# A gathered row block seeded into PSUM by ScalarE before two accumulating products

### What is the reference?

```python
hi = h[ei]
hj = h[ej]
x = jnp.concatenate((hi, hj, d2), axis=-1)
msg = jax.nn.silu(x @ mW1 + mb1)
msg = _layer_norm(msg, ln_g, ln_b)
msg = jax.nn.silu(msg @ mW2 + mb2)
agg = jax.ops.segment_sum(msg, ei, num_segments=h.shape[0])
```

### What does the change do?

ScalarE copies the gathered rows of group n-1 into ps_pre, right after the dst_row operation of the turn. The two products of TensorE no longer start a new accumulation but add to what lies there, and ScalarE's SiLU reads ps_pre and writes the rows. VectorE's sum is gone; its bn_stats now waits for the bn_aggr of the group before. Ahead of the loop TensorE writes each of the two ps_pre banks once with a product over all 512 columns.

```diff
@@ -982,7 +982,8 @@
         onehot_turned = sem("onehot_turned")
         onehot_t_ready = sem("onehot_t_ready")
         a_gathered = sem("a_gathered")
-        pre_ready = sem("pre_ready")
+        bits_set = sem("bits_set")
+        seeded = sem("seeded")
         silu_ready = sem("silu_ready")
         tile_stats = sem("tile_stats")
         stats_ready = sem("stats_ready")
@@ -1055,11 +1056,17 @@
                                      ).then_inc(dst_ready, 1)
 
             place_rows(0, 0)
+            act.wait_ge(bits_set, 2)
 
             def step(j, r, live):
                 n = RING * j + r
                 if live(-1):
                     place_rows(n + 1, (r + 1) % RING)
+                if live(1):
+                    g, q = n - 1, (r - 1) % RING
+                    act.wait_ge(b_landed[q], 32 * (j + (r >= 1)))
+                    nc.scalar.activation(ps_pre[q % 2][:], rows[q][:].rearrange("p i f -> p (i f)"), ACT.Copy
+                                         ).then_inc(seeded, 1)
                 if live(4):
 
                     g, q = n - 4, (r - 4) % RING
@@ -1091,14 +1098,18 @@
                                          ).then_inc(hi_ready, 1)
                 if live(1):
                     g, x = n - 1, rows[(r - 1) % RING]
-                    act.wait_ge(pre_ready, g + 1)
-                    nc.scalar.activation(x[:], x[:], ACT.Silu).then_inc(silu_ready, 1)
+                    act.wait_ge(a_gathered, g + 1)
+                    nc.scalar.activation(x[:].rearrange("p i f -> p (i f)"), ps_pre[(r - 1) % 2][:], ACT.Silu
+                                         ).then_inc(silu_ready, 1)
 
             pipeline(act, step, 6)
 
         @block.tensor
         def _(pe):
             pe.wait_ge(table_in, 16)
+            for k in range(2):
+                pe.matmul(ps_pre[k][:], w2_hi[:, 0, 0:P], w2_hi[:].rearrange("p c n -> p (c n)"), start=True, stop=True
+                          ).then_inc(bits_set, 1)
 
             def step(j, r, live):
                 n = RING * j + r
@@ -1109,15 +1120,14 @@
 
                     g, k = n - 1, (r - 1) % 2
                     pe.wait_ge(onehot_t_ready, g + 1)
-                    if live(1 + 2):
-
-                        pe.wait_ge(pre_ready, g - 1)
+                    pe.wait_ge(seeded, g + 1)
                     for i in range(2):
                         pre = ps_pre[k][:, i * D:(i + 1) * D]
                         pe.matmul(pre, onehot_t[:, k, i, :], a_hi[:, ds(b[i], 1), :].rearrange("p o f -> p (o f)"),
-                                  start=True, stop=False)
+                                  start=False, stop=False, skip_group_check=True)
                         mm = pe.matmul(pre, onehot_t[:, k, i, :],
-                                       a_lo[:, ds(b[i], 1), :].rearrange("p o f -> p (o f)"), start=False, stop=True)
+                                       a_lo[:, ds(b[i], 1), :].rearrange("p o f -> p (o f)"), start=False, stop=True,
+                                       skip_group_check=True)
                     mm.then_inc(a_gathered, 1)
                 if live(0):
                     pe.wait_ge(onehot_ready, n + 1)
@@ -1210,6 +1220,9 @@
                 if live(2):
                     g, q = n - 2, (r - 2) % RING
                     dve.wait_ge(silu_ready, g + 1)
+                    if live(3):
+
+                        dve.wait_ge(stats_ready, g)
                     for i in range(2):
                         nc.vector.bn_stats(st6[:, i, :], rows[q][:, i, :]).then_inc(tile_stats, 1)
                 if live(7):
@@ -1231,13 +1244,6 @@
                     for i in range(2):
                         ag = nc.vector.bn_aggr(mv[:, q, i, :], st6[:, i, :])
                     ag.then_inc(stats_ready, 1)
-                if live(1):
-                    g, q = n - 1, (r - 1) % RING
-                    dve.wait_ge(a_gathered, g + 1)
-
-                    dve.wait_ge(b_landed[q], 32 * (j + (r >= 1)))
-                    x = rows[q][:].rearrange("p i f -> p (i f)")
-                    nc.vector.tensor_tensor(x, x, ps_pre[q % 2][:], ALU.add).then_inc(pre_ready, 1)
 
             pipeline(dve, step, 7, turns=1)
```

### What does the profiler show before the change?

One profiled execution on the slowest core, in us unless ns is written; L12 is line 12 of the kernel. 1 busy time (PEld: TensorE's weight loads), 2 busy tenths in 40 slices (PEclk: granted clock), 3 DMA queues, 4 the chain that ended last, 5 costly groups with the idle time before them and its releaser, 6 DMA issues. The chain is left out here.

```text
span 2660.1 us, 63199 instructions
## 1 busy us (share of the span) xinstructions
PE 2021.8 (76%) x14160; PEld 1862.6 (70%) x14161; DVE 2100.5 (79%) x6765; ACT 1692.5 (64%) x3817; POOL 1766.6 (66%) x2247
## 2 busy tenths in 40 slices
PE   0000595008999999999999999999999969819990
PEld 0000484007999999999999999999999857719980
DVE  9995474028999999999999999999999837746766
ACT  5440121027888888888888888888888835518870
POOL 0007777737887878878878878788788714765660
PEclk9999998558999999999999999999999989959995
DMA  5000243012222222222222222222222354534548
GB/s 162 0 0 9 72 145 95 6 37 73 73 73 72 71 71 73 73 71 71 73 71 73 72 70 73 71 73 72 70 74 72 69 166 123 149 113 140 159 141 296
DMA packets 139315, 230.56 MB, mean 87 GB/s; under 512 B 33241, under 2 KB 88991, under 8 KB 138964
## 3 DMA queue, kind: packets, MB, share of 16 engines
q0 software_dynamic: 60672, 139.93, 18.1%
q1 hardware_dynamic: 69508, 81.69, 10.1%
q10 hardware_dynamic: 9040, 7.85, 0.9%
HBM read 167.41 MB, written 61.73 MB: 86 GB/s over the span
## 5 line engine op out<-in xcount | busy, mean ns | idle before, releaser
L1035 POOL DMA_INDIRECT rows<-b_rows,dst_row x838 | 841.5, 1004 | 229.8 <-issue 146.8
L1162 PE MATMUL ps_z<-w_hi,t_hi 128*128 128x256 f32 x1676 | 547.2, 326 | 0.0
L1149 PE MATMUL ps_agg<-rows,onehot 128*126 128x256 f32 x1676 | 454.4, 394 | 18.8 <-DVE node_rows L1184 16.3
L1163 PE MATMUL ps_z<-w_lo,t_hi 128*128 128x256 f32 x1676 | 468.0, 279 | 0.0
L1164 PE MATMUL ps_z<-w_hi,t_lo 128*128 128x256 f32 x1676 | 467.7, 279 | 0.0
L1068 ACT ACTIVATE rows<-rows,shift,rstd_m 128x256 f32<-128x256 f32 x838 | 452.5, 587 | 0.0
L1184 DVE TENSOR_TENSOR node_rows<-node_rows,ps_agg 126x256 f32 x838 | 345.3, 412 | 105.4 <-issue 88.7
L460 POOL DMA_INDIRECT sorted_edges<-pay,place x245 | 240.9, 983 | 279.7 <-DVE place L802 199.5
L1095 ACT ACTIVATE rows<-rows 128x512 f32<-128x512 f32 x419 | 265.0, 632 | 188.3 <-DVE rows L1240 182.9
L1149 PEld LDWEIGHTS ps_agg<-rows,onehot 128*126 128x126 f32 x1676 | 281.2, 187 | 74.2 <-DVE node_rows L1184 23.8
L1045 POOL TENSOR_TENSOR rstd_m<-mv_m,half_m 128x2 f32<-128x2 f32 x419 | 306.8, 732 | 35.0
(11 more groups left out here) (316 smaller groups left out, 4359.4 us busy)
## 6 DMA issues: line engine op xcount, KB each, us to landing
x_e<-by_expert SPq DMA_DIRECT2D x56, 260.0 KB, 3.0
rows<-b_rows,dst_row POOLq DMA_INDIRECT x838
y_back<-y_rows SPq DMA_DIRECT2D x49, 252.0 KB
b_rows<-b_out SPq DMA_DIRECT2D x50, 126.0 KB
u_rows<-u_out SPq DMA_DIRECT2D x50, 126.0 KB
xh_rows<-xh_out SPq DMA_DIRECT2D x50, 126.0 KB
u_row_up<-u_rows SPq DMA_DIRECT2D x50, 126.0 KB
xh_row_up<-xh_rows SPq DMA_DIRECT2D x50, 126.0 KB
```

Of the source, the lines that this page charges most:

```text
L1035: nc.gpsimd.indirect_dma_start(rows[r][:, i, :], None, dram["b_rows"], bass.IndirectOffsetOnAxis(ap=dst_row[:, r, i:i + 1], axis=0)).then_ ...
L1149: mm = pe.matmul(ps_agg[0:BIN, i * D:(i + 1) * D], onehot[:, q, i, 0:BIN], rows[q][:, i, :], start=True, stop=True)
L1162: pe.matmul(z, t_hi[:, k, i, c, :], w2_hi[:, c, :], start=(c == 0), stop=False)
L1163: pe.matmul(z, t_hi[:, k, i, c, :], w2_lo[:, c, :], start=False, stop=False)
```

### How long did it take before?

| what | us |
|---|---|
| median of 3 runs | 2664.86 |
| span of the profiled execution | 2660.1 |
| TensorE busy (matmul) | 2021.8 (76%) |
| VectorE busy | 2100.5 (79%) |
| ScalarE busy | 1692.5 (64%) |
| GpSimd busy | 1766.6 (66%) |

### Did it help?

Slower: a run takes 3.6% more time than it did.

The changed kernel took 2761.43 us, the median of 4 runs (2756.21 to 2765.14), against 2664.57 us before. The ratio is 1.0364, with a 95% interval of 1.0349 to 1.0379: 96.9 us slower. The profiled execution has a span of 2754.5 us (2660.1 before).

A forecast was written before the change was run, and what follows sets the result against it. The prediction took in-order ScalarE, waiting for gathered rows in a three-turn loop, as the bound: 3.82 us a turn, 0.18 over before, times 419 turns is 75 us more, giving 2740 us, between 2690 and 2810.

The forecast's parts named there:

- The direction: Whole kernel: slower by over 0.2%, chance 0.90; within 0.2%, 0.04; faster by over 0.2%, 0.06.
- The loop of three turns: Message stage: SiLU, statistics, power, gathers, landing, copy take 11.2 to 12 us; 3.82 a turn taken, 75 us more.
- The leg of the loop: Within the message loop: the first SiLU leads straight to VectorE's statistics, about 2.2 us.
- the price of the pass: ScalarE's turn: one more 128x512 pass costs 0.55 us against 0.42 us of wait; 3.74 us a turn, 42 us more.
- the other side: Message stage: copy costs at most 0.4 us, gathers run ahead, TensorE's 3.5 us sets the turn; near 2610 us.

### Why was the prediction right, and where it was not?

**The direction and the size.** The forecast was 2740 us with a range of 2690 to 2810; the kernel took 2761.43 us against 2664.57 before.

**The main cause.** ScalarE does its list in order, and the new copy of the gathered rows into PSUM stands near the start of its turn, ahead of normalisation and second SiLU, where the sum on VectorE had stood at the end. The rows are not there yet: ScalarE waits 0.28 us a turn for them, and since the next gathers hang on that same work, the whole message stage settles at 3.86 us a turn in place of 3.64; the 0.21 us between them (unrounded), times 419 turns, are 88 of the 96.9 us. When the copy read a block that is always there, with every pass kept, the kernel took 2655.26 us. When the gathers were issued one group earlier, with the same work, it took 2658.53 us. So the loss comes from when the rows land relative to the copy, and not from the number of passes.

**The loop of three turns.** The copy of a group leads to its first SiLU, that to the statistics, these to GpSimd's eps and power operations and the two gathers behind them, and the landed rows to the copy three turns later. The prediction put this loop at 11.2 to 12 us, 3.7 to 4.0 a turn, and took 3.82. The trace shows 11.4 us for three turns in a calm stretch (3.80) and 3.86 on average. Of its parts, copy to SiLU took 3.44 us (3.7 forecast), the SiLU's end to the end of the statistics 2.21 (2.2 forecast), eps to the end of the gathers 3.74 (3.6 forecast), and the landing 1.81 us from the second gather's end (1.7 to 2.5 forecast). One run bears the loop out in size: with the statistics moved ahead of VectorE's first sum, and 1.22 us more in the loop by that, the turn grew by 0.41 to 0.43 us, where a third is 0.41. Without the eps operation, with 0.16 us less in it, the turn shrank by 0.11, where a third would be 0.05; here the loop is not the whole account.

**The leg of the loop that was drawn wrong.** The prediction went from the first SiLU straight to the statistics. In the trace VectorE's sum into node_rows, which stands ahead of the statistics, waits about 1.0 us a turn for TensorE's bin sum, and so for the second SiLU; the statistics start 0.34 us after the start of that sum. The two legs differ little in length here, which is why the number held.

**The step that failed: the price of the pass.** The prediction counted 0.55 us for one more pass over 128x512 on ScalarE, against 0.42 us of room, and so 3.74 us a turn and 42 us from this alone. ScalarE's busy time rose by only 0.42 us a turn (3.11 to 3.53), and without the wait for rows its turn is 3.58 us, under the 3.64 of before. The kernel before with such a pass added, and nothing else, took 2667.46 us against 2665.36. The pass by itself is free here, and the 42 us did not come. The forecast of 2740 us did not rest on them: it took the longer loop, with 75 us.

**What was missed: GpSimd's own list and the eps operation.** GpSimd's small operation on 128x2 that adds epsilon took 350 ns in place of 208, because it now falls beside other work of VectorE: in the trace it runs from 1275.08 to 1275.52, beside the one-hot comparison (1275.04 to 1275.45). With the gathers issued earlier it took 188 ns. It adds 0.14 us a turn to GpSimd's list and to the loop. The other 0.07 us of the 0.21 is GpSimd's wait for the statistics, in 24 turns of 104; in the rest GpSimd ran its list through, so the longer list held the turn as well as the loop did. What the longer eps costs is therefore an estimate between a third of 0.14 us and all of it, 20 to 59 us of the 96.9. No run parts it from the late rows: in both kernels that lost the wait for rows, eps was also back at 188 ns. The Trainium skill, "GPSIMD Engine Reference", section 1 (Specifications), says that GpSimd shares its SBUF interfaces with VectorE and that the two contend when a VectorE instruction has two SBUF inputs. The one-hot comparison has two, and the trace agrees: 0.44 us beside it, 188 ns away from it.

**Why the other side did not come.** The strongest way to a faster kernel had the turn fall to TensorE's 3.5 us, near 2610 us. Even with the wait for rows gone it is 3.60 us and 2655 to 2659 us. GpSimd's list (two gathers of about 1.0 us with gaps of 0.19 and 0.30, eps, power, and pauses of up to 1.8 us) then takes the whole turn with next to no wait on another engine. Taking 656 ns off VectorE is worth 0.25 to 0.4% here, since GpSimd stood right behind it.

### What carries over to other kernels?

When work moves from one in-order engine to another, ask what it waits for and where in the new engine's turn it stands, before pricing its length: a free pass in the wrong place cost 3.6%. In a software pipeline add up the loop that leads from a wait back to its own producer and divide by the turns it spans; if that comes near the turn, either move the consumer late or give the producer one more group of lead. Look also at what shares a resource with the engines whose timing shifts: a small operation that came to lie beside another engine's work took 350 ns in place of 208. And before relieving the busiest engine, look for another whose list is as long: the gain ends there.

### What did the runs show of the hardware that was not expected?

- Neighbouring ScalarE passes overlap: after the starts of passes of 597 and 592 ns the next instruction starts 0.49 and 0.48 us later. A pass of 602 ns raised the busy time by only 0.42 us a turn, together with a SiLU that took 592 ns from PSUM (632 from SBUF).
- With the eps operation gone GpSimd's power took 993 ns in place of 714: it then came to stand right behind the statistics, and ran beside the same one-hot comparison of VectorE. Where it ran beside VectorE's statistics, which read one block, as it did in both kernels without the wait for rows, eps took 188 ns.
- In the kernel with the statistics first, VectorE was idle for 0.88 us ahead of the sum at 1308.59, with no wait in the profile. In the code two register loads stand there, which count as no busy time; that they are the cause is read from their place, and no run takes them out.
